# Row statistics of a layer-norm sandwich: small TensorE matmuls removed, variance rows fused

## The diff under test

All calls of `t_warm` are removed, and with them the lists `c3_warm` and `f6_warm`. In `ln_rows`, and in the same sequence written out before the third layer norm, the square of the mean is computed on ScalarE, and subtracting it and adding EPS are one VectorE instruction.

```diff
-        def t_warm(sem, val):
-            wait("T", sem, val)
-            t_run(lambda t: t.matmul(ps_sq[0:1, 0:8], onescol[0:1, 0:1],
-                                     onescol[0:1, 0:8], start=True, stop=True))
-
         def ln_rows(ps_need_t, with_zm):
             tgt = row_zm if with_zm else row_m
             wait("V", s_t, ps_need_t)
-            r = v_inc(lambda v, tgt=tgt: v.tensor_scalar_mul(tgt[:], ps_sq[0:1, :], 1.0 / D))
-            wait("V", s_v, r)
-            t_warm(s_v, r)
-            r = v_inc(lambda v: v.tensor_scalar_mul(row_a[:], ps_sqq[0:1, :], 1.0 / D))
-            wait("V", s_v, r)
-            t_warm(s_v, r)
-            r = v_inc(lambda v, tgt=tgt: v.tensor_mul(row_b[:], tgt[:], tgt[:]))
-            wait("V", s_v, r)
-            t_warm(s_v, r)
-            r = v_inc(lambda v: v.tensor_sub(row_a[:], row_a[:], row_b[:]))
-            wait("V", s_v, r)
-            t_warm(s_v, r)
-            va = v_inc(lambda v: v.tensor_scalar_add(row_a[:], row_a[:], EPS))
+            r1 = v_inc(lambda v, tgt=tgt: v.tensor_scalar_mul(tgt[:], ps_sq[0:1, :], 1.0 / D))
+            wait("S", s_v, r1)
+            rs = s_inc(lambda s, tgt=tgt: s.activation(row_b[:], tgt[:], AF.Square))
+            r2 = v_inc(lambda v: v.tensor_scalar_mul(row_a[:], ps_sqq[0:1, :], 1.0 / D))
+            wait("V", s_v, r2)
+            wait("V", s_s, rs)
+            va = v_inc(lambda v: v.scalar_tensor_tensor(row_a[:], row_a[:], EPS,
+                                                        row_b[:], ALU.add, ALU.subtract))
             wait("S", s_v, va)
-            t_warm(s_v, va)
             r = s_inc(lambda s: s.activation(row_b[:], row_a[:], AF.Ln))
             wait("S", s_s, r)
-            t_warm(s_s, r)
             sa = s_inc(lambda s: s.activation(row_inv[:], row_b[:], AF.Exp, scale=-0.5))
...
-            for sem, val in c3_warm:
-                t_warm(sem, val)
...
+            rs = s_inc(lambda s: s.activation(row_b[:], row_m[:], AF.Square))
             wait("V", s_t, stats_d_done)
             r = v_inc(lambda v: v.tensor_scalar_mul(row_a[:], ps_sqq[0:1, :], 1.0 / D))
             wait("V", s_v, r)
-            t_warm(s_v, r)
-            r = v_inc(lambda v: v.tensor_mul(row_b[:], row_m[:], row_m[:]))
-            wait("V", s_v, r)
-            t_warm(s_v, r)
-            r = v_inc(lambda v: v.tensor_sub(row_a[:], row_a[:], row_b[:]))
-            wait("V", s_v, r)
-            t_warm(s_v, r)
-            va = v_inc(lambda v: v.tensor_scalar_add(row_a[:], row_a[:], EPS))
+            wait("V", s_s, rs)
+            va = v_inc(lambda v: v.scalar_tensor_tensor(row_a[:], row_a[:], EPS,
+                                                        row_b[:], ALU.add, ALU.subtract))
...
             for tt in range(4):
                 r1 = v_inc(lambda v, tt=tt: v.reduce_max(m1s[:, tt:tt + 1],
                                                          lg[:, tt * 8:(tt + 1) * 8],
                                                          axis=AX.X))
                 wait("V", s_v, r1)
-                t_warm(s_v, r1)
...
             rwq = v_inc(lambda v: v.tensor_mul(wqt[:], el[:], mskt[:]))
             wait("V", s_v, rwq)
-            t_warm(s_v, rwq)
...
-            for sem, val in f6_warm:
-                t_warm(sem, val)
```

More of the change, by code:

```diff
@@ L391, in build_nc @@
             yb = [ybf0, ybf1]
-            c3_warm = []
             for k in range(KT):
@@ L403, in build_nc @@
                     xt[:, k * C:(k + 1) * C], xt[:, k * C:(k + 1) * C], yb[k % 2][:]))
-                if k < 2:
-                    c3_warm += [(s_v, r), (s_v, vc), (s_gc, c3k[k])]
-            for sem, val in c3_warm:
-                t_warm(sem, val)
             vv_c_done = cnt["v"]
@@ L498, in build_nc @@
                 wait("V", s_v, rq)
-                t_warm(s_v, rq)
                 rl = v_inc(lambda v, tt=tt: v.scalar_tensor_tensor(l2t[:],
@@ L505, in build_nc @@
                 wait("V", s_v, rl)
-                t_warm(s_v, rl)
                 r2 = v_inc(lambda v, tt=tt: v.reduce_max(m2s[:, tt:tt + 1], l2t[:],
@@ L509, in build_nc @@
                 wait("V", s_v, r2)
-                t_warm(s_v, r2)
                 v_inc(lambda v, tt=tt: v.tensor_scalar(mskt[:, tt * 8:(tt + 1) * 8],
@@ L522, in build_nc @@
             s_rt = cnt["s"]
-            t_warm(s_s, s_rt)
             wait("V", s_s, s_rt)
@@ L526, in build_nc @@
             wait("V", s_v, ra)
-            t_warm(s_v, ra)
             rb = v_inc(lambda v: v.reciprocal(dens[:], dens[:]))
@@ L531, in build_nc @@
             wait("V", s_v, rc)
-            t_warm(s_v, rc)
             rwq = v_inc(lambda v: v.tensor_mul(wqt[:], el[:], mskt[:]))
             wait("V", s_v, rwq)
-            t_warm(s_v, rwq)
             for tt in range(4):
@@ L597, in build_nc @@
             wait("V", s_s, bc_f)
-            f6_warm = []
             for k in range(KT):
@@ L610, in build_nc @@
                     ost[k % 2][:], yb[k % 2][:], xt[:, k * C:(k + 1) * C]))
[L611 to L614, removed]
                 wait("Y", s_gc, f6k[k])
```

## What the kernel has to compute

```python
def reference(x, weight, bias, W_base, b_base, W_router, lora_A, lora_B):
    x = x + layernorm(layernorm(x) @ weight.T + bias)
    xf = layernorm(x)
    logits = xf @ W_router.T                                  # 8 experts
    topk_p, topk_i = top_k(softmax(logits), 2)
    topk_p = topk_p / sum(topk_p)
    w = sum(one_hot(topk_i, 8) * topk_p[..., None], axis=1)
    h = einsum('td,erd->ter', xf, lora_A)                     # rank 16
    lora = einsum('ter,eor,te->to', h, lora_B, w) * 2.0
    x = x + layernorm(xf @ W_base.T + b_base + lora)
    return x
# x is (4, 4096, 4096); both large matrices are 4096 x 4096;
# layernorm(x) = (x - mean) / sqrt(var + 1e-5), over the last axis
```

## Where the time went without the edit

| what | value |
|---|---|
| time, median of 2 runs | 3492.96 us (3427.54 and 3558.39) |
| the profiled execution's own time | 3422.18 us |
| its span, slowest core | 3420.6 us |
| spans of the 8 cores | 3400.8 to 3420.6 us |
| granted TensorE clock, mean, by core | 0.818 to 0.822 |
| TensorE matmul busy | 2406.4 us (70%) |
| VectorE busy | 651.3 us (19%) |
| ScalarE busy | 544.5 us (16%) |
| GpSimd busy | 574.0 us (17%) |
| L188, the small matmuls | 504 records, 39.1 us |

### Its profile

The page is one execution under the profiler, slowest core; times in us unless marked ns, Lnnn a source line. Parts: engine busy times, 40 slices in busy tenths (PEclk is TensorE's granted clock), DMA queues, the critical chain, the costliest instruction groups (busy, mean ns, idle before and its releaser), DMA issues.

```text
span 3420.6 us, 29305 instructions; the slowest of 8 cores (3400.8 to 3420.6 us)
## 1 busy us (share of the span) xinstructions
PE 2406.4 (70%) x10520; PEld 993.9 (29%) x10708; DVE 651.3 (19%) x1243; ACT 544.5 (16%) x1001; POOL 574.0 (17%) x777
## 2 busy tenths in 40 slices
PE   2688754888625997399923999379952799549980
PEld 0233312333201442144400344034420244124430
DVE  0400055000124002700033100730022300550003
ACT  3111121111121112111122111201113111211110
POOL 0011131011130112211131111401122011401113
PEclk7699965999856998599965899579975799669995
DMA  7399922999651441034333343014334144014422
GB/s 174 63 214 209 210 65 51 202 205 211 161 169 60 142 147 67 26 115 140 127 117 105 114 149 118 26 59 142 135 108 161 64 152 139 26 39 140 140 95 92
DMA packets 127980, 417.26 MB, mean 122 GB/s; under 512 B 12768, under 2 KB 12896, under 8 KB 127584
## 3 DMA queue, kind: packets, MB, share of 16 engines
q0 software_dynamic: 74336, 279.05, 30.9%
q1 hardware_dynamic: 36864, 102.78, 7.9%
q10 hardware_dynamic: 16640, 33.56, 3.0%
HBM read 383.98 MB, written 102.76 MB: 142 GB/s over the span
## 4 chain that ended last, share of the span: by engine, by line
PE 47%; DMA 25%; DVE 15%; issue 6%; ACT 3%; POOL 3%; DVEq 0%; another core or an unknown queue 0%; ACTq 0%; POOLq 0%; SPq 0%
PE P L577 20%; PE P L369 19%; DMA wsc<-wbh 7%; DMA out<-ost 6%; DMA wbh<-wF 5%; DMA wbh<-wA 4%; DVE ybf L399 3%; DMA xt<-xT 3%; DVE ybf L457 3%; DVE ybf L285 3%; POOL ost L609 2%; DVE ybf L396 2%; PE ps_sq L331 1%; PE ps_sqq L335 1%; PE ps_mbc L218 1%
## 5 line engine op out<-in xcount | busy, mean ns | idle before, releaser
L369 PE MATMUL P<-u,wbh 128*128 128x512 bf16 x4004 | 968.5, 393 | 143.8 <-DVE u L288 82.6
L577 PE MATMUL P<-u,wbh 128*128 128x512 bf16 x4016 | 924.7, 386 | 62.7 <-DMA wbh<-wF 49.2
L369 PEld LDWEIGHTS P<-u,wbh 128*128 128x128 bf16 x4096 | 404.1, 99 | 699.9 <-issue 257.3
L577 PEld LDWEIGHTS P<-u,wbh 128*128 128x128 bf16 x4096 | 403.0, 99 | 570.1 <-issue 114.8
L322 POOL DMA_DIRECT2D wbh<-wsc x384 | 201.1, 528 | 1600.1 <-PE P L584 803.1
L349 ACT CAST zb<-P 128x512 bf16<-128x512 f32 x256 | 149.8, 585 | 1981.1 <-PE P L373 814.4
L194 DVE TENSOR_SCALAR row_zm<-ps_sq 1x512 f32<-1x512 f32 x8 | 5.4, 679 | 2125.5 <-PE ps_sqq L337 2125.5
L258 PE MATMUL ps_sq<-xbf,ones 128*1 128x512 bf16 x128 | 58.4, 554 | 270.0 <-ACT sq L250 270.0
L609 POOL TENSOR_TENSOR ost<-ybf,xt 128x512 f32<-128x512 bf16 x128 | 148.9, 1163 | 331.0 <-DVE ybf L606 331.0
L402 POOL TENSOR_TENSOR xt<-xt,ybf 128x512 f32<-128x512 f32 x128 | 153.7, 1202 | 165.8 <-DVE ybf L399 162.7
L188 PE MATMUL ps_sq<-onescol 1*1 1x8 f32 x504 | 39.1, 166 | 176.4 <-POOL ost L609 94.0
(11 more groups left out here) (89 smaller groups left out, 1152.8 us busy)
## 6 DMA issues: line engine op xcount, KB each, us to landing
wbh<-wsc POOLq DMA_DIRECT2D x192, 544.0 KB, 4.7
wbh<-wsc POOLq DMA_DIRECT2D x192, 512.0 KB, 3.9
wsc<-wbh SPq DMA_DIRECT2D x64, 544.0 KB, 8.0
xt<-xT ACTq DMA_DIRECT2D x16, 2048.0 KB, 10.4
wsc<-wbh SPq DMA_DIRECT2D x64, 512.0 KB, 7.1
out<-ost SPq DMA_DIRECT2D x128, 256.0 KB, 2.8
wbh<-wA POOLq DMA_DIRECT2D x32, 544.0 KB, 11.5
wbh<-wF POOLq DMA_DIRECT2D x32, 544.0 KB, 11.3
```

Source lines behind the costliest of these rows:

```text
L369: t_run(lambda t, oc=oc, k=k, wt=wt: t.matmul(P[oc % 2][:], wt, u[:, k * C:(k + 1) * C], start=(k == 0), stop=False))
L577: t_run(lambda t, oc=oc, k=k, wt=wt: t.matmul(P[oc % 2][:], wt, u[:, k * C:(k + 1) * C], start=(k == 0), stop=False))
```

## Measured

New time over old: 0.9932, so faster.

| what | before | after |
|---|---|---|
| median of all runs | 3427.54 us (27 runs) | 3414.69 us (28 runs) |
| lowest | 3414.92 us | 3386.2 us |
| ratio, after to before | | 0.9932, 95% interval 0.9914 to 0.9949 |
| the profiled execution's own time | 3422.18 us | 3384.54 us |
| spans of the 8 cores | 3400.8 to 3420.6 us | 3361.4 to 3382.7 us |

The kernel became 0.7% faster, which is 23 us (0.0068 x 3427.54), with an interval of 17 to 29 us. Both medians contain executions in which the cores of one die ran at a lower clock; the ratio leaves those out, and it is the better number of the two.

The account below looks back on a forecast made before the run. The prediction took a serial chain on single-partition rows, run 16 times, as the bound. Rows (21 us) and router (2 us) sum to 23 us off the undisturbed 3422 to 3428 us, giving 3403 us, range 3386 to 3428 us.

Parts of the forecast that it names:

- the shorter serial row work: Layer norm rows, 16 passes: square on ScalarE and one fused instruction save 1.3 us per pass, 21 us in all.
- the sum, 23 us: Whole kernel: 21 us from the rows plus 2 us from the router, giving about 3403 us, 0.7% less.
- two-input row step: Fused variance instruction: lasts 0.68 us like other two-input row steps and starts 0.78 us before its reader.
- The overlap: Layer norm rows: the square runs on ScalarE beside the scaling of the second sum; no separate size given.
- The small matmuls didn't hold the clock: Row work: with them the granted clock was already 0.55 between 2937 and 2940 us, so little is lost there.
- The slower way the forecast named: 8 large matmul stage starts: TensorE at 1.2 GHz for 6 us more work each, costing 48 us; 3450 us.
- The router term: Router: without 20 queued small matmuls the reader of w_bf starts about 0.5 us sooner, 2 us over four chunks.
- the two residual stages: Small matmuls there are done while rows are still being processed, and cost and bring nothing.

## Review

### Why the prediction was right

**The main cause is the shorter serial row work, and it was sized nearly rightly.** The layer norm's rows are made 16 times, each time with everything else waiting. The product, the difference and the addition of EPS (three dependent VectorE steps, 2.07 us to the start of Ln) became one fused step of 0.78 us beside a square on ScalarE. The forecast for that was 1.3 us in each pass and 21 us in all. In the pass behind the first matmul of chunk 4 the way from the first row step to Ln went from 3.64 to 2.28 us, and all 16 passes from 162.1 to 139.8 us, 22.3 us less. The timed gain was 23 us (ratio 0.9932, interval 0.9914 to 0.9949). With the fused rows alone, and the small matmuls kept, the ratio was 0.9926 (0.9895 to 0.9956); with two dependent row steps put back behind the fused one in each pass the gain was gone (1.0001, 0.9977 to 1.0025).

**That the sum, 23 us, met the measured 23 us so closely is in part luck.** Up to the start of the broadcast the rows gave 1.37 us in 12 passes and 1.23 us in the 4 of the third layer norm, 21.4 us against the 21 forecast. Another 1.2 us came from something the forecast didn't name: in 11 of the 128 passes the broadcast now began, and in part ran, before the clock had fallen. In one pass in each core 0.28 us were lost. The router gave 1.1 us where 2 were forecast. These errors offset each other.

**The fused step cost what other two-input row steps did.** The forecast took a two-input row step of 0.68 us as its measure; the fused one took 0.68 us. The overlap was right as well: ScalarE starts the square at 2912.33 us, while VectorE scales the second sum from 2912.16 us. What the sum left out is a small gain in the first two steps. Before, the second scaling waited for a semaphore and started 0.78 us behind the first; without that wait it starts 0.60 us behind it, overlapping its end. The Trainium skill, "VectorE: DVE Perf Modes", section "The DRAIN you can't avoid", says that the next instruction otherwise starts only when the one before it has left the pipe, and that one that is not held starts earlier. This trace agrees as to the earlier start: without the wait the second scaling starts 0.08 us before the first, of 0.68 us, has ended. The fused step then waits for the square (0.23 us in the timeline), so only 0.07 of these 0.18 us reach Ln.

**The small matmuls didn't hold the clock, as forecast.** Behind the large matmuls the granted clock fell to 0.50 at a median of 2.6 us after the first row step with them, and at 2.6 us without them and with the rows unchanged (1.9 to 5.3 us in both). In both of these kernels the broadcast behind a large matmul starts 5.14 us after the first row step, and so it ran at a granted clock of 0.50 to 0.52, that is at or close to 1.2 GHz. In "TensorE: Matmul & The Clock Gate", Part 1, the Trainium skill says that the throttled state is the default and activity releases it; the trace agrees in so far as the clock fell while nothing but six small matmuls ran on TensorE between the sums over the features and the broadcast. The slower way the forecast named, 6 us of half clock at each of 8 matmul starts for 3450 us, didn't occur. From the start of the first large matmul to the clock's rise to 1.00 it was 38.7 us before, 39.4 us after and 38.4 us with the small matmuls alone removed, and from the start of the second 3.6, 3.9 and 2.7 us. Everything but the passes, the router and the store stage took 2740.4 us before and 2742.4 us after.

**The router term was too large, by a little.** The 20 small matmuls queued in the router held up the matmul that reads the routing weights of the tokens, `w_bf`. The forecast for their removal was 0.5 us in each chunk and 2 us in all, from the 0.58 us between `w_bf` and its reader in chunk 4. That gap became 0.15 us, so 0.43 us was about right for that chunk. But the mean gap of the 8 cores was 0.18, 0.50, 0.31 and 0.52 us in chunks 1 to 4, and became 0.15 us in all, and the four routers together went from 57.5 to 56.4 us, 1.1 us less. The step that was mis-sized is to take one chunk's gap for all four: the routers of chunks 1 and 3 did not become shorter at all (14.08 to 14.22 and 14.21 to 14.22 us), those of chunks 2 and 4 by 0.73 and 0.56 us.

**The small matmuls of the store stage may not have been free.** The forecast said that those in the two residual stages cost and bring nothing. For the first of these stages this holds: from the first applied tile to the next row work it took 220.0 us over four chunks before and 220.5 us after. For the stage that stores the output it isn't settled. The four profiled executions that had small matmuls there spent 447 to 460 us in it, the four without 435 to 442 us. Four things speak against reading that difference, 12.7 us between before and after, as their cost. The last chunk's stage has 5.8 us of it (87.5 and 81.7 us), though TensorE has no other work behind its small matmuls and nothing waits for them. In one kernel without any the last chunk's stage took 87.5 us, as much as before. The last twelve of the 32 tiles, where none of them ran, differ as the first ten do (31.4 against 30.4 us in a chunk, and 29.0 against 27.8 us, means of the four kernels with and the four without). And the profiled executions of three of the four kernels without them were the shortest executions that these kernels had (3384.54, 3406.0 and 3409.31 us), while that of before, 3422.18 us, lay near its median of 3427.54. The timed ratio puts a bound on it: at its lower end, 0.9914, the gain is 29 us, of which 23.4 us are the passes and the router, so if nothing else changed at most 6 us are left for this stage. Between nothing and 6 us it stays open.

### What to carry to other kernels

Count the dependent steps of a one-partition chain that all engines wait for, and price each by the distance between starts in the timeline, not by its busy time: here 0.78 us for a step of 0.68 us, and 32 steps put back cost about 24 us of the kernel (14 to 34 us by the intervals). Moving one step to an idle engine and fusing two others pays though busy time stays the same in sum. Before keeping matmuls whose only task is to hold the clock, look at the granted clock of the stretch that they are to protect, with them in.

### What the runs showed of the hardware that was not expected

- A broadcast is cheaper if the row work ahead of it is short enough to start it before TensorE's clock falls. From the first row step to the broadcast it was 5.14 us before, and after it 3.77 us. The clock fell at 1.9 to 5.3 us. So before, the broadcast (to the first copy out of it) took 3.78 to 3.90 us in every pass. After, it took 2.5 to 3.6 us in the 11 of 128 passes in which the clock fell at 4.1 us or later, nearly all of them in chunk 1. The two outer cases, chunk 1 behind the second matmul, core 6 and then core 7 of the kernel after, with the windows of their broadcasts (columns as in the window rows above):

```profile
893.66 0.68 DVE L189 TENSOR_SCALAR row_zm<-ps_sq 1x512 f32<-1x512 f32 x1 [321.14 <-PE ps_sqq L325]
...
897.43 1.09 PE L206 MATMUL ps_mbc<-row_zm,onescol 1*128 1x512 f32 x2 [3.88 <-ACT row_inv L200]
...
901.16 0.42 DVE L571 TENSOR_TENSOR ybf<-zb,mbc_bf 128x512 bf16<-128x512 bf16 x1 [5.32 <-ACT ibc_bf L214]
897.43:900.03 2.60, 2.41 (x4) 0.63 (x4) 0.00 (x0) 0.04 (x1) 0.00 (x0) 0.76 0.00 0
...
908.59 0.68 DVE L189 TENSOR_SCALAR row_zm<-ps_sq 1x512 f32<-1x512 f32 x1 [327.62 <-PE ps_sqq L325]
...
912.36 2.04 PE L206 MATMUL ps_mbc<-row_zm,onescol 1*128 1x512 f32 x2 [3.88 <-ACT row_inv L200]
...
917.42 0.43 DVE L571 TENSOR_TENSOR ybf<-zb,mbc_bf 128x512 bf16<-128x512 bf16 x1 [6.65 <-ACT ibc_bf L214]
912.36:916.26 3.90, 3.74 (x4) 1.12 (x4) 0.00 (x0) 0.01 (x1) 0.00 (x0) 0.50 0.00 0
```

The first pass takes 7.51 us, the second 8.84 us, and before it was 10.2 us on every core. This isn't an effect of the missing small matmuls: with the fused rows alone, and the small matmuls kept, 7 of 128 broadcasts were short in the same way. With two row steps put back none was, and these passes took 10.41 us alike.
- In one pass, behind the first matmul in chunk 4, the broadcast took 0.28 us longer with the fused rows than without, on every core and with or without the small matmuls. No run shows why.
- The stage bound by output stores differs by up to 25 us between kernels whose transfers in it are alike (435.0 to 460.0 us over four chunks), as much as the whole effect under study. One profiled execution on each side can't show an effect of that size there.
